# Reordering the out product, the turn of o and the weight loads in a fused attention and feed-forward kernel

## The diff under test

Nothing is computed differently; work is put in another order on four queues.

- TensorE: from u = 2 on the out product stands directly behind the ok product, and the q projection behind the out product (it was the other way round). In units 0 and 1, which have no out product, the order stays.
- ScalarE: the split of the second half of Wo stands ahead of the evacuation of the second gate/value job instead of behind it; the evacuation of wT moves in the units that do it on the chip.
- VectorE: o_turn of the unit before and, for i = 3, the two lo_vg stand before the score step instead of behind it. o_turn stands ahead of far_lo.
- SyncE: store_o goes from behind load_w to the start of the unit, load_oT stands behind load_w and ahead of store_k, and load_vg (eight loads, for i = 1) goes from the end of the unit to the place behind store_e.

```diff
@@ block.sync @@
             load_q8(u)
+            if u - 1 <= FAR:
+                store_o(u - 1)
             if i == 2:
                 load_skq(pair, 1)
             store_e(u + 1)
+            if i == 1:
+                load_vg(pair)
             if u in W_FAR:
                 store_w(u)
             load_e(u + 1)
             if u in W_FAR:
                 load_w(u)
             if u - 1 <= FAR:
-                store_o(u - 1)
+                load_oT(u - 1)
             store_k(u + 1)
...
-            if u - 1 <= FAR:
-                load_oT(u - 1)
             store_c(u + 1)
             load_k(u + 1)
             load_c(u + 1)
             if i == 1:
                 load_skq(pair, 0)
-                load_vg(pair)
             store_q8(u)
@@ block.tensor, unit @@
             v = product_of(u)
-            if not last:
+            if v is None:
                 job(QT, nu, ni)
-            if v is None:
-                job(VG0, nu, ni)
             else:
                 pe.wait_ge(s_oh, 2 * (v + 1))
                 pe.wait_ge(s_ol, 2 * (v + 1))
...
             if v is not None and not last:
+                job(QT, nu, ni)
+            if not last:
                 job(VG0, nu, ni)
-            if not last:
                 job(VG1, nu, ni)
@@ block.scalar, unit @@
+            if u not in W_FAR and product_of(u) is not None:
+                wT_evac(u)
             if last:
-                wT_evac(u)
                 ffn.fuse_hi(act, 0, 0)
                 ffn.tanh(act, 0, 1)
             if not last:
                 evac(QT, nu, ni)
-            if u not in W_FAR and product_of(u) is not None and not last:
+            if product_of(u) is None:
                 wT_evac(u)
...
                 evac(VG0, nu, ni)
-            if product_of(u) is None:
-                wT_evac(u)
+            if outputs:
+                split_o(u // B, 1)
             if not last:
                 evac(VG1, nu, ni)
-            if outputs:
-                split_o(u // B, 1)
@@ block.vector, unit @@
             value_states(u)
+            if u and u - 1 <= FAR:
+                o_turn(u - 1)
             if u > FAR + 1:
                 out_lo(u - 1, A)
             elif u > 1:
                 far_lo(u - 2)
+            if i == 3 and not tail:
+                for k in range(2):
+                    lo_vg(pair_of_next(u), k)
...
-            if u and u - 1 <= FAR:
-                o_turn(u - 1)
-            if i == 3 and not tail:
-                for k in range(2):
-                    lo_vg(pair_of_next(u), k)
             if last:
                 ffn.times_up(dve, 0, 0)
             if v is not None:
```

## The program it belongs to

```python
q, k, v, s = heads(n @ Wq), heads(n @ Wk), heads(n @ Wv), clip(heads(n @ Ws))   # n = layernorm(x), x is (4, 512, 512)
z = cumlogsumexp(s, axis=time); p = exp(s - z)
ok = scan(hk = hk * g_t + k_t p_t, q_t . hk)             # one row of 64 slots per token
ov = scan(hv = hv * g_t + p_t v_t, softmax(ok) . hv)
o = ov * rsqrt(mean(ov * ov) + eps) * g_norm_weight
o = o * silu(n @ Wg)
x = x + o.reshape(b, t, 2048) @ Wo
x = x + down(silu(gate(n2)) * up(n2))                    # n2 = layernorm(x), quantised weights
```

## Baseline

| | |
|---|---|
| median of 3 runs | 1367.03 us (1366.91 to 1367.05) |
| the profiled execution | 1366.91 us, span 1365.2 us |
| TensorE matmul busy | 1332.2 us (98%) |
| VectorE busy | 1087.6 us (80%) |
| ScalarE busy | 410.3 us (30%) |
| GpSimd busy | 142.1 us (10%) |
| granted TensorE clock | 9 (see below) in every slice |
| DMA share of 16 engines, busiest queue | 44.8% |
| Wo load of 256 KB, issue to landing | 3.8 us (median) |

### One profiled run, no edit

How to read it: one execution, slowest core, us unless ns; L and a number is a source line. 1 busy time by engine, 2 the same in 40 slices (tenths; PEclk the granted TensorE clock), 3 DMA queues, 4 the chain that set the end, 5 groups by cost and what they waited for, 6 DMA issues and landing times.

```text
span 1365.2 us, 23090 instructions
## 1 busy us (share of the span) xinstructions
PE 1332.2 (98%) x8711; PEld 1112.2 (81%) x8711; DVE 1087.6 (80%) x1708; ACT 410.3 (30%) x1187; POOL 142.1 (10%) x106
## 2 busy tenths in 40 slices
PE   6999999999999999999999999999999999999998
PEld 5788888888888888888888888888888778888886
DVE  8888888888998899889988998899777865545354
ACT  4333323322332233223322332333223333222221
POOL 3001101110120021001100110111100010000000
PEclk9999999999999999999999999999999999999999
DMA  6147556655655565557555755575322530000000
GB/s 185 48 104 171 119 114 144 139 116 109 154 125 116 117 166 124 120 114 171 130 118 117 169 125 117 120 168 118 76 79 43 162 107 1 31 1 31 0 32 31
DMA packets 500554, 144.49 MB, mean 106 GB/s; under 512 B 359648, under 2 KB 491616, under 8 KB 500448
## 3 DMA queue, kind: packets, MB, share of 16 engines
q1 hardware_dynamic: 500448, 143.08, 44.8%
HBM read 85.80 MB, written 57.21 MB: 105 GB/s over the span
## 4 chain that ended last, share of the span: by engine, by line
PE 74%; DVE 22%; issue 2%; ACT 1%; DMA 1%; SPq 0%; POOL 0%; DVEq 0%
PE bank L487 14%; PE bank L489 13%; PE bank L488 13%; PE bank L118 13%; PE bank L1633 6%; DVE cT L1076 4%; PE bank L711 4%; DVE y L1189 2%; PE bank L619 2%; DVE cT L1073 2%; PE bank L632 2%; DVE oT_lo L1052 1%; PE bank L637 1%; PE bank L694 1%; DVE o L1157 1%
## 5 line engine op out<-in xcount | busy, mean ns | idle before, releaser
L487 PE MATMUL bank<-wvg_hi,xT_hi 128*128 128x512 f32 x512 | 205.7, 402 | 12.5 <-DVE g L1084 12.5
L489 PE MATMUL bank<-wvg_hi,xT_lo 128*128 128x512 f32 x512 | 199.8, 390 | 0.0
L488 PE MATMUL bank<-wvg_lo,xT_hi 128*128 128x512 f32 x512 | 199.6, 390 | 0.0
L771 ACT ACTIVATE a_and_v<-bank 128x256 f32<-128x256 f32 x128 | 49.0, 383 | 328.2 <-PE bank L489 328.2
L487 PEld LDWEIGHTS bank<-wvg_hi,xT_hi 128*128 128x128 f32 x512 | 96.2, 188 | 35.5 <-issue 16.1
L489 PEld LDWEIGHTS bank<-wvg_hi,xT_lo 128*128 128x128 f32 x512 | 96.1, 188 | 20.5
L488 PEld LDWEIGHTS bank<-wvg_lo,xT_hi 128*128 128x128 f32 x512 | 96.3, 188 | 17.9
L1076 DVE RECIPROCAL cT<-cT 128x512 f32<-128x512 f32 x32 | 107.3, 3353 | 1.1
L1024 POOL TENSOR_TENSOR rstd<-ssq,neg_half 128x8 f32<-128x8 f32 x32 | 52.4, 1636 | 509.3 <-DVE ssq L1131 509.3
L487 PE MATMUL bank<-wo_hi,oT_hi 128*128 128x512 f32 x256 | 99.9, 390 | 0.0
L489 PE MATMUL bank<-wo_hi,oT_lo 128*128 128x512 f32 x256 | 99.6, 389 | 0.0
(11 more groups left out here) (165 smaller groups left out, 3030.4 us busy)
## 6 DMA issues: line engine op xcount, KB each, us to landing
o_transposed<-o SPq DMA_DIRECT2D x27, 512.0 KB, 3.4
oT_lo<-o_transposed SPq DMA_DIRECT2D x108, 128.0 KB, 3.0
fp_weights<-q SPq DMA_DIRECT2D x28, 318.0 KB, 2.8
e_tokens<-k_tok_then_wT SPq DMA_DIRECT2D x31, 256.0 KB, 2.3
e_tok<-e_tokens SPq DMA_DIRECT2D x124, 64.0 KB, 2.4
c_tokens<-cT SPq DMA_DIRECT2D x31, 256.0 KB, 3.0
cT<-c_tokens SPq DMA_DIRECT2D x124, 64.0 KB, 2.3
w_slots<-p SPq DMA_DIRECT2D x27, 256.0 KB, 2.4
```

Of the source, the lines that this page charges most:

```text
L487: pe.matmul(dst, w_hi, m_hi, start=(k == 0), stop=False)
L488: pe.matmul(dst, w_hi, m_lo, start=False, stop=False)
L489: last = pe.matmul(dst, w_lo, m_hi, start=False, stop=(k == n - 1))
L771: return act.activation(dst, src, ACT.Copy)
```

## Forecast, written ahead of the run

The prediction took TensorE, busy for 98% of the span, to bound the repeated part of the kernel. Its sum was 1367 - 8 (gate waits) + 24 (stall before the out product) + 7 (late Wo load) = 1390 us, range 1368 to 1408.

## On the chip

Change in run time: +4.1%.

The changed kernel took 1423.51 us (median, 1419.91 to 1426.15), the kernel before 1367.04 us on the same chip: a ratio of 1.041, 95% interval 1.0386 to 1.0434. It is 56.5 us slower.

What follows compares the result with a forecast made beforehand.

Steps and rivals of the forecast that it cites:

- the stall before the out product: TensorE waits for oT_lo, pushed later by the turn of o: 13 units at 0.5 us, 14 at 1.6, 28 us, 24 counted.
- the late load of Wo: Second Wo split ahead of ScalarE's evacuation, load 3.8 us later: TensorE loses 2.5 us in six units, 15 us, 7 counted.
- The credit of 8 us: TensorE's third gate/value job waits for VectorE's gate, 12.5 us in 17 waits; an earlier gate wins back 8 us.
- The rival side: oT_lo still ends before TensorE needs it, no stall is added, gate waits vanish: 1359 us; chance of faster 0.12.

## Review

### Why the prediction was wrong

The prediction said 1390 us, 1368 to 1408; the kernel took 1423.5 us against 1367.0. It had the sign, but the time lay above its range, and the loss was 2.5 times the one forecast (56.5 against 23 us).

Term by term: for the stall before the out product it counted 24 us, and putting the turn of o back behind the oT_lo subtraction gave back 21.9. For the late load of Wo it counted 7 us, and putting back the split of Wo and the eight loads as well gave back 32.1 more. For the gate waits it counted a gain of 8 us, and the kernel that was left, with the out product still ahead of the q projection, was 2.1 us slower than before.

**The main cause of the measured outcome.** The change puts eight weight loads (gate and value) early on the one queue that issues the DMAs, ahead of the store and the load of w (the softmax weights of the slots, turned by way of DRAM) and of the load of the second half of Wo. In the same units it puts the split of that half of Wo ahead of the evacuation of a gate/value job on ScalarE. The load lands 27.2 us behind the start of the unit, ScalarE idles 9.0 us for it, and the gate, the mask (a multiplication with a triangle on VectorE) and 16 matmuls of TensorE follow late. This made each of six units 5.6 us longer, 33.8 us in all. With both parts undone (and the turn of o behind the oT_lo subtraction, which alone gives 1401.6 us) the kernel took 1369.5 us: the pair costs 32 us. With only the split put back it took 1399.3 us, with only the loads put back 1395.2 us, each from 1423.5. So either alone removes most of it: the larger part of the loss is a late load meeting an in-order engine.

**The step that failed: the size of this term.** The prediction named the chain (late Wo load, late evacuation, late gate and mask), with 2.5 us in each of six units, 15 us, and then counted 7, because earlier work on the queue might give part back. Nothing was given back. It put the load 4.7 us later than before and the evacuation 7.6 us later; they came 5.7 and 8.8 us later in the unit whose timeline is shown. Three things were missing or cut, and with the smaller waits they make up the 33.8 us:

- The waits for the mask alone were 14.7 us in six units, up to 3.4 each, as large as the full term of 15. Halving it had no row behind it.
- The same eight loads also stand ahead of the w store and the w load, and TensorE waits for w. That was 9.4 us in seven units, 8.9 of it in the six units i = 1, and no term of the sum had it, though the load that it delays is in the diff of the same queue. With only the eight loads put back that wait was gone from the list.
- TensorE ran slower behind the long waits. In the six units i = 1 together its matmuls were busy for 206.2 us, where they had been for 195.5 before: 10.7 us more for the same work. Around the 16 matmuls that follow 3.41 us of idle time the profile shows this (columns: stretch and its length, busy time and count of TensorE, its weight loads, VectorE, ScalarE, GpSimd, granted clock, DMA share, GB/s):

```profile
663.20:665.30 2.10, 2.08 (x9) 2.08 (x10) 2.06 (x4) 0.00 (x0) 0.00 (x0) 0.50 0.69 114
667.00:669.00 2.00, 2.00 (x10) 1.63 (x9) 1.97 (x4) 1.21 (x8) 0.00 (x0) 1.00 0.00 0
```

The granted clock was 0.50, the lower level of 1.2 GHz, after the engine had sat idle, and 1.00 again at 667. The 16 matmuls took 3.41 us and not 1.95, so 1.5 us more for this unit. Over the kernel this group of 512 matmuls was busy for 67.3 us instead of 62.2. The Trainium skill, "TensorE: Matmul & The Clock Gate", section "The HAM clock gate", says that the throttled clock is the default and activity releases it, with 1.2 GHz for the idle state and 2.4 GHz for the busy one. By that rule a wait can cost more than its own length, and this trace agrees: the 3.41 us of idle time cost 1.5 us more in the matmuls behind them.

**The credit of 8 us: wrong.** The prediction expected to win back the waits for the gate, 12.5 us. They did vanish, but with all three costly parts undone the kernel was still 2.1 us slower than before (ratio 1.0013, 1.0004 to 1.0023). The units i = 1 won 0.47 us each, 2.8 in all. The units i = 2 lost 0.66 each, 4.6 in all, with a wait of 0.42 us for oT_lo, which the q projection no longer hides. In the units i = 3 such a wait, of 0.30 us, took the place of the gate wait; three of the seven were longer than before, by 2.8 us together, with waits of 1.10, 1.57 and 0.36 us for w. The end of the kernel won 3.0 us, and its start lost 1.3. There, in units 0 and 1, the first gate/value job now stands behind the transposes of w, and TensorE waits 3.4 us for w; the prediction had no term for it, and no run took that part back alone.

**The stall before the out product: right.** The prediction said that the out product would need oT_lo while the turn of o held it up, by 0.5 us in 13 units and 1.6 us in 14, 28 us, of which it counted 24. The waits were 27.4 us in 26 units: 0.34 us each in the twelve units i = 1 and 4, and 1.55 to 1.77 us each in the fourteen units i = 2 and 3. (Its sum for the end of oT_lo behind the turn, 603.93, should be 603.99, which changes nothing.) The units i = 4 grew by 0.54 us and i = 2 by 1.78; i = 3 grew by 1.37, since the gate wait of 0.64 us there went at the same time. With only the turn put behind the subtraction the kernel took 1401.6 us, 21.9 less, and the wait fell to 5.1 us. Of this stall the order on VectorE makes the larger part. The 5.1 us that stayed stood in the fourteen units where a GpSimd subtraction lies over VectorE's work on this stretch; that it is their cause is argued from that overlap, as no run moved it.

**The rival side: no.** The fastest outcome named, 1359 us, needed oT_lo to come before TensorE asks for it. It came late in all 26 units that have it.

### What to carry to other kernels

When an instruction is moved ahead on an in-order queue, list what now stands behind it, on that queue and on the engine that waits for it, and find for each the time at which its reader asks: here eight loads held nothing up at the end of the unit, yet further ahead they delayed a w load and a Wo load that TensorE was soon waiting for, the second by way of ScalarE and VectorE. A stall that the rows give should enter the sum in full; a discount needs a row too. And on an engine that is 98% busy, what stands between a product and its operand is worth its length as slack: with the q projection (12 matmuls, 2.8 us in the trace of the kernel before) moved away, waits for oT_lo of up to 1.77 us came to light where there had been none.

### What the runs showed of the hardware

The two kernels whose units i = 1 are near 38.7 us long show the slower TensorE in the mean granted clock of whole executions too: it was 0.990 to 0.995 in the changed kernel and 0.990 to 0.994 with only the turn moved back, and 0.998 to 0.999 in the three with the split, the loads or all three parts put back. The slowest of these executions, 1426.15 and 1406.67 us, each had the lowest mean clock of their kernel, 0.990. The drop follows a wait but not every wait, and the length of the wait alone does not tell which: in the run with only the turn moved back the same 16 matmuls took 2.05 us behind 2.73 us of idle time and 3.06 us behind 2.37 us.

Where a GpSimd subtraction of 1.48 us lay over them, two VectorE operations with two inputs in SBUF took 2.39 us instead of 1.29. The turn of o, with one input, took 1.23 to 1.24 us in all 27 units and all six kernels, wherever it stood. The Trainium skill, "SBUF — State Buffer", section "SBUF: two separate sides", states that these two engines share a port pair which one instruction holds for its whole length while the other blocks, and that a VectorE operation with two SBUF inputs needs it against a GpSimd operation that reads SBUF. The 1.10 us more agree with a blocked operation; no run here moved the GpSimd work alone.
